# A state-space block with a routed expert layer: softplus worked out in place in the PSUM slots of its projections, decay columns zeroed once

## The chip, the core and the metric

The kernel runs on one core of a Trainium2 chip. The metric is the time of one execution on the device in microseconds, the median of several runs. In profile rows PE is TensorE (PEld its weight loads), DVE is VectorE, ACT is ScalarE, POOL is GpSimd, and SP issues most of the DMAs.

## The reference, cut to what matters

The input is x of shape (4, 256, 256) with a context of (4, 256, 128). Each of the 4 batches goes through a selective state-space model over its 256 positions, with 256 channels of 16 states, is gated by silu of the normalised x, and is added to x; then each position goes through the two best of 8 experts, and their mean is added.

```python
u = _silu(conv(in_proj(ctx)) + conv_b)
x_dbl = einsum('ke,bel->bkl', x_proj_w, u)           # 8 rows dt_lo, 16 rows B, 16 rows C
delta = softplus(einsum('er,brl->bel', dt_proj_w, dt_lo) + dt_proj_b)
A = -exp(A_log)
state = state * exp(delta * A) + (delta * u) * B      # for each position l, starting at zero
y = sum_n(state * C) + D * u
x = x + tanh(g_xattn) * (y * silu(layernorm(x)))
out = x + tanh(g_ffn) * mean(top 2 of relu(layernorm(x) @ expert_w + expert_b))
```

Softplus is computed as relu(v) + ln(1 + e) with e = exp(-|v|), and with a correction for what the addition 1 + e rounds away.

## The kernel before

**Tiling.** Channels and states of a batch make 4096 rows, 8 steps of 512 rows; a step has four strips of 128 rows (partitions) and 256 positions. Two strips fill one PSUM bank of 512 columns. One such half step is "bank m", m from 0 to 63, 16 for each batch. For each m, TensorE spreads delta and delta * u from 32 channels onto 128 rows (`spread_unit(m)`, L1067: one matmul into `du_ps`, a ring of 3, and one into `delta_ps`, a ring of 2); ScalarE takes the exponentials (`exp_delta(m)`, L632, two instructions of 128x256, into the ring `da` of 4); VectorE multiplies `du_ps` by the repeated B (`make_dbu`, L843, called the mult below) and runs the recurrence over the bank (`scan`, L852). For every second m GpSimd multiplies the states by C (`scale_states`, L581, 128x1024), and TensorE sums them over the 16 states into `y_ps` (L1109, L1111). The scan runs over two strips in one instruction. At the first column of each strip the state has to start anew, so `delta_of` writes 1e30 into column 0 of `vals[:, 0]` (L834); the exponential of that is 0, and the decay there is 0. `a_neg` is kept at -1e-27 or below for this.

**Who waits for whom.** The spread of bank m+2 stands in TensorE's turn m. It needs the scan of bank m-1 to be done (`scanned`), and its second matmul the exponentials of bank m (`da_ready`). VectorE's turn m is the mult of bank m+1, the scan of bank m, then the tasks of m. ScalarE's turn m is the exponentials of bank m+2, then the tasks of m. Every engine executes its instructions in program order.

**Tasks.** All else is a task with a bank: the tables `PREPARE` (for batch b, relative to its first bank) and `FINISH` (for batch b, relative to the first bank of the next one), and `bank_of` for the 16 expert units of a batch. For each of batches 1 to 3: `dt_lo`, `b_rep`, `c_rep` (TensorE projects u, ScalarE copies), `dt0` and `dt1` (TensorE projects dt, ScalarE takes abs and relu), `soft` (ScalarE: exp, 1 +, ln), `delta` (VectorE), `high`, `mid` (ScalarE) and `rest`, `low` (GpSimd), which split the values into three bf16 parts. SP sends the parts to HBM and back into `stack`, from which TensorE spreads them (`turn_parts`, queued behind `low`). After a batch: `gate`, `yt`, `residual`, `normalize`, `xt`, `logits`, `choose`, then 16 expert units (two tiles of 8), whose relus ScalarE takes and whose sums GpSimd makes.

**Slots.** The results of all projections, transposes and expert units go into `work`, two PSUM slots taken in turn (`order`, `open_slot`). A slot is free again when its reader has signalled `work_free`. TensorE waits in program order for a slot, and with it all that is queued behind.

## Time and profile before

| | before |
|---|---|
| median of 3 runs (lowest to highest) | 203.67 us (203.58 to 204.61) |
| the profiled execution | 203.65 us |
| its span, first to last instruction | 201.9 us |
| TensorE matmuls, busy | 173.3 us (86%) |
| VectorE, busy | 175.1 us (87%) |
| ScalarE, busy | 127.7 us (63%) |
| GpSimd, busy | 120.4 us (60%) |
| mean granted TensorE clock | 0.89 of 2.4 GHz |

Times of rows are microseconds from the first instruction. A busy engine need not be the one that the others wait for, and which engine that is changes with the stage. The stages are: loads, input projection and convolution to about 20 us; banks 0 to 30 without experts to about 98 us; banks 31 to 63 with the experts of batches 0 to 2 beside them to about 168 us; the rest of the experts after that.

### The profile page before, as it was taken

What the parts mean: (1) busy time and instruction counts of PE and PEld (TensorE: products, weight loads), DVE (VectorE), ACT (ScalarE), POOL (GpSimd) and SP (SyncE); (2) the same over time, 40 slices, a digit from 0 to 9 for tenths busy, and PEclk for the clock granted to TensorE, in tenths of its full rate; (3) what the DMA queues carried; (4) which work ended last, traced back from release to release, by engine and by line L of the source; (5) the groups of instructions that cost most, each with busy time, mean ns of one, the idle gap of its engine ahead of it and who ended that gap; (6) DMA issues with size and microseconds to landing.
All of it is one profiled execution on the core that took longest, in us unless ns stands there. A gap on an engine that the chain in (4) does not pass through costs nothing.

```text
span 201.9 us, 3015 instructions
## 1 busy us (share of the span) xinstructions
PE 173.3 (86%) x984; PEld 100.3 (50%) x984; DVE 175.1 (87%) x300; ACT 127.7 (63%) x282; POOL 120.4 (60%) x95
## 2 busy tenths in 40 slices
PE   7799996159854998997999879999999999989993
PEld 6268861024220123542656437466565765677761
DVE  0596799997999999989999979988898886699994
ACT  2379569998973461968387576756568474244552
POOL 0050429649971966988099999999989592200000
PEclk9999997558965555995799999999999999999999
DMA  5900244932711003050010407600000000001120
GB/s 185 340 28 3 64 118 116 322 113 65 198 52 29 23 12 96 0 156 0 3 55 0 106 1 193 173 0 0 0 3 2 0 0 5 0 26 40 38 81 28
DMA packets 18368, 13.49 MB, mean 67 GB/s; under 512 B 1864, under 2 KB 17712, under 8 KB 18224
## 3 DMA queue, kind: packets, MB, share of 16 engines
q1 hardware_dynamic: 17024, 12.19, 20.4%
q10 hardware_dynamic: 1328, 1.10, 1.8%
q8 instruction: 8, 0.13, 0.3%
q14 instruction: 8, 0.07, 0.1%
HBM read 9.08 MB, written 4.19 MB: 66 GB/s over the span
## 4 chain that ended last, share of the span: by engine, by line
PE 33%; DVE 27%; issue 18%; POOL 14%; ACT 4%; DMA 2%; POOLq 1%; SPq 0%; DVEq 0%; ACTq 0%
PE work L1154 10%; DVE state L852 9%; POOL state L581 8%; DVE du_ps L843 5%; PE work L1051 4%; PE y_ps L1111 4%; PE du_ps L1067 3%; DVE conv L806 3%; PE delta_ps L1067 2%; ACT da L632 2%; DVE sp_rest L823 2%; DVE x L969 2%; DMA ctx<-ctxt 2%; DVE relus L921 2%; PE du_ps L1035 2%
## 5 line engine op out<-in xcount | busy, mean ns | idle before, releaser
L581 POOL TENSOR_TENSOR state<-state,c_rep 128x1024 f32<-128x1024 f32 x31 | 73.2, 2369 | 20.2 <-DVE state L852 20.1
L852 DVE TENSOR_TENSOR_SCAN state<-da,du_ps 128x512 f32<-128x512 f32 x64 | 77.3, 1208 | 0.3 <-ACT da L632 0.3
L1154 PE MATMUL work<-ew,xnt 128*128 128x256 f32 x256 | 64.6, 385 | 0.4
L632 ACT ACTIVATE da<-delta_ps,a_neg 128x256 f32<-128x256 f32 x128 | 53.0, 471 | 18.1 <-PE delta_ps L1067 14.4
L843 DVE TENSOR_TENSOR du_ps<-du_ps,b_rep 128x512 f32<-128x512 f32 x64 | 43.6, 681 | 7.9 <-PE du_ps L1067 6.5
L1154 PEld LDWEIGHTS work<-ew,xnt 128*128 128x128 f32 x256 | 44.6, 193 | 9.8 <-DVE relus L921 2.0
L736 ACT ACTIVATE relus<-work,mask 128x256 f32<-128x256 f32 x50 | 23.7, 473 | 30.1 <-PE work L1154 28.1
L1067 PE MATMUL du_ps<-stack,spread 96*128 96x512 bf16 x60 | 26.1, 435 | 16.9 <-DVE state L852 15.2
L1067 PE MATMUL delta_ps<-stack,spread 96*128 96x512 bf16 x60 | 26.2, 437 | 0.0
L1111 PE MATMUL y_ps<-state,gather 128*32 128x256 f32 x256 | 23.1, 444 | 0.0
L1067 PEld LDWEIGHTS du_ps<-stack,spread 96*128 96x128 bf16 x60 | 6.1, 101 | 33.7 <-DVE state L852 18.7
L499 POOL TENSOR_TENSOR vals_rest<-vals,parts 128x1024 f32<-128x1024 f32 (+1 forms) x5 | 8.7, 1738 | 10.4 <-ACT parts L692 10.4
L1051 PE MATMUL work<-u,w_xp 128*128 128x256 f32 (+1 forms) x48 | 14.4, 430 | 0.0
L1152 PE MATMUL work<-eb_rows,ones 128*128 128x256 bf16 x50 | 13.9, 279 | 0.2 <-ACT xnt L716 0.2
L1111 PEld LDWEIGHTS y_ps<-state,gather 128*32 128x32 f32 x256 | 5.6, 115 | 14.7 <-issue 13.5
L732 ACT ACTIVATE relus<-relus,mask 128x256 f32<-128x256 f32 x14 | 7.1, 509 | 7.0 <-DVE relus L921 7.0
L509 POOL TENSOR_TENSOR parts<-vals_rest,parts 128x1024 bf16<-128x1024 f32 (+1 forms) x5 | 8.7, 1740 | 4.0 <-ACT parts L699 4.0
L806 DVE SCALAR_TENSOR_TENSOR conv<-delta_ps,vec,conv 128x510 f32<-128x510 f32 (+2 forms) x6 | 4.1, 739 | 7.4 <-ACT conv L621 7.3
L1152 PEld LDWEIGHTS work<-eb_rows,ones 128*128 128x128 bf16 x50 | 4.9, 98 | 10.8 <-issue 7.8
L1051 PEld LDWEIGHTS work<-u,w_xp 128*128 128x128 f32 (+1 forms) x48 | 7.3, 164 | 5.7 <-issue 3.8
L1035 PE MATMUL du_ps<-ones 128*128 128x128 bf16 x118 | 8.8, 243 | 1.0 <-POOL ones L474 1.0
L1035 PEld LDWEIGHTS du_ps<-ones 128*128 128x128 bf16 x118 | 8.2, 111 | 2.0 <-POOL ones L474 1.0
(104 smaller groups left out, 209.1 us busy)
## 6 DMA issues: line engine op xcount, KB each, us to landing
turn<-parts SPq DMA_DIRECT2D x9, 256.0 KB, 2.6
stack<-turn SPq DMA_DIRECT2D x18, 128.0 KB, 2.9
ew<-ew_in SPq DMA_DIRECT2D x1, 2048.0 KB, 8.2
xs<-x_in ACTq DMA_DIRECT2D x1, 1024.0 KB, 8.8
out<-x SPq DMA_DIRECT2D x8, 128.0 KB, 1.7
turn<-parts SPq DMA_DIRECT2D x6, 128.0 KB, 1.9
stack<-turn SPq DMA_DIRECT2D x12, 64.0 KB, 2.1
ctx<-ctxt SPq DMA_DIRECT2D x2, 256.0 KB, 5.2
```

The source lines that it names most:

```text
L581: nc.gpsimd.tensor_tensor(strips, strips, c_wide, ALU.mult).then_inc(scaled, 1)
L632: ins = nc.scalar.activation(da[:, m % DA_RING, cols], delta_ps[:, m % 2, cols], ACT.Exp, scale=a_neg[:, at:at + 1])
L736: nc.scalar.activation(relus[:, tile % 2, e * DI:(e + 1) * DI], ps, ACT.Relu, scale=mask[:, b, unit // NE, e:e + 1]).then_inc(free_of("exp ...
L806: ins = nc.vector.scalar_tensor_tensor(out=acc[:, :, lag:], in0=ps[:, :, :L - lag], scalar=v("conv_w", h * DC + DC - 1 - lag), in1=acc[:, ...
L843: nc.vector.tensor_tensor(bank, bank, b_wide, ALU.mult).then_inc(dbu_done, 1)
L852: nc.vector.tensor_tensor_scan(state[:, m // NU % RING, cols], da[:, m % DA_RING, :], du_ps[:, m % DU_RING, :], 0.0, ALU.mult, ALU.add).th ...
L1035: nc.tensor.matmul(du_ps[:, DU_RING - 1, 0:P], ones[:], ones[:], start=True, stop=True)
L1051: ins = nc.tensor.matmul(ps[0:cols.stop - cols.start, :], w_xp[:, h, cols], u[:, b, h, :], start=(h == 0), stop=(h == H - 1))
L1067: return nc.tensor.matmul(bank, spread[:, k, :], stack[:, b % 2, which, strips, :], start=True, stop=True)
L1111: ins = nc.tensor.matmul(y_ps[j * STRIP:(j + 1) * STRIP, h, :], gather[:, k, :], state[:, i % RING, j * L:(j + 1) * L], start=False, stop= ...
L1152: nc.tensor.matmul(ps, ones[:], eb_rows[:, cols], start=True, stop=False)
L1154: ins = nc.tensor.matmul(ps, xnt[:, b, t, k, :], ew[:, k, cols], start=(k == 0 and rows), stop=(k == 1))
```

## The change

Three things change.

**Softplus of batches 1 to 3 in the two slots.** `soft` writes exp(-|v|) into the two slots of `dt0` and `dt1` themselves, over their contents, and VectorE works on in the same place: the three instructions that make delta read and write the slots, and only delta * u goes to `vals`. ScalarE then copies delta from the slots to `vals[:, 0]`, two instructions of 128x256, frees the slots with them, waits for both copies, and goes on with `high` as before. The slots were freed by relu, right behind the projections; now they stay taken from `dt0` until `high`. As the two slots must be slot 0 and slot 1 in that order, `in_slots` swaps tasks where a count is odd. Batch 0 keeps the old form.

**First columns of the decay.** GpSimd zeroes column 0 of each strip of `da` once, the exponentials leave that column out (255 of 256), and the memsets of `vals` and the bound on `a_neg` go.

**Tables.** `PREPARE`, `FINISH`, `UNITS_FROM` and `UNITS_LATE` get other numbers. By bank:

| task | before | after |
|---|---|---|
| batch 1: rest; mid | 5; 7 | 4; 8 |
| batch 2: c_rep; mid; low | 8; 20; 24 | 17; 17; 18 |
| batch 3: c_rep; dt0; dt1; soft | 24; 25; 26; 28 | 33; 26; 26; 26 |
| batch 3: delta; high and rest; mid; low | 30; 31; 36; 38 | 28; 29; 31; 32 |
| batch 0: first expert unit; last | 30; 44 | 31; 45 |
| batch 2: gate | 51 | 50 |

```diff
-    (("dt_lo", -26), ("b_rep", -25), ("c_rep", -24), ("dt0", -23), ("dt1", -22), ("soft", -20), ("delta", -18), ("high", -17), ("rest", -17), ("mid", -12), ("low", -10)),
+    (("dt_lo", -26), ("b_rep", -25), ("c_rep", -15), ("dt0", -22), ("dt1", -22), ("soft", -22), ("delta", -20), ("high", -19), ("rest", -19), ("mid", -17), ("low", -16)),
...
+        def exp_of(b):
+
+            if b == 0:
+                return sp_exp[:]
+            assert order["dt0", b] % WORK == 0 and abs(order["dt1", b] - order["dt0", b]) == 1
+            return work[:, :, 0:L]
...
+            nc.gpsimd.memset(da[:].rearrange("p r (j l) -> p (r j) l", l=L)[:, :, 0:1], 0.0).then_inc(da_zeroed, 1)
...
-                    cols = slice(j * L, (j + 1) * L)
+                    cols = slice(j * L + 1, (j + 1) * L)
...
-                nc.scalar.activation(sp_exp[:, hs], sp_abs[:, hs], ACT.Exp, scale=-1.0).then_inc(sp_exped, 1)
+                e = exp_of(b)[:, hs]
+                nc.scalar.activation(e, sp_abs[:, hs], ACT.Exp, scale=-1.0).then_inc(sp_exped, 1)
...
                 act.wait_ge(vals_done, parcels(b, n))
+                if b:
+                    for h in range(H):
+                        nc.scalar.activation(vals[:, 0, h, :], exp_of(b)[:, h, :], ACT.Copy).then_inc(
+                            free_of(f"dt{h}", b), 1)
+                    await_read(act, "dt0", b)
+                    await_read(act, "dt1", b)
...
-                link(nc.vector.scalar_tensor_tensor(out=sp_rest[:, hs], in0=sp_one[:, hs], scalar=-1.0,
-                                                    in1=sp_exp[:, hs], op0=ALU.add, op1=ALU.subtract))
+                e = exp_of(b)[:, hs]
+                rest = sp_rest[:, hs] if b == 0 else e
+                link(nc.vector.scalar_tensor_tensor(out=rest, in0=sp_one[:, hs], scalar=-1.0, in1=e, op0=ALU.add,
+                                                    op1=ALU.subtract))
                 dve.wait_ge(sp_lned, parcels(b, n))
-                link(nc.vector.tensor_tensor(sp_rest[:, hs], sp_ln[:, hs], sp_rest[:, hs], ALU.subtract))
+                link(nc.vector.tensor_tensor(rest, sp_ln[:, hs], rest, ALU.subtract))
+                delta = vals[:, 0, hs] if b == 0 else e
+                link(nc.vector.tensor_tensor(delta, sp_relu[:, hs], rest, ALU.add))
...
-                link(nc.vector.tensor_tensor(vals[:, 0, hs], sp_relu[:, hs], sp_rest[:, hs], ALU.add))
                 dve.wait_ge(u_done, b + 1)
-                link(nc.vector.tensor_tensor(vals[:, 1, hs], vals[:, 0, hs], u[:, b, hs], ALU.mult))
-
-                nc.vector.memset(vals[:, 0, hs, 0:1], RESET).then_inc(vals_done, 1)
+                nc.vector.tensor_tensor(vals[:, 1, hs], delta, u[:, b, hs], ALU.mult).then_inc(vals_done, 1)
```

ScalarE from the table load behind the gates of z (bank 4) to bank 7, before: `da` are the exponentials, `parts<-vals` is high of batch 1, `parts<-vals_rest` is mid.

```order
L650 ACT_TABLE_LOAD
L632 ACTIVATE da<-delta_ps,a_neg 128x256 x2
L692 ACTIVATE parts<-vals 128x1024
L632 ACTIVATE da<-delta_ps,a_neg 128x256 x2
L654 ACTIVATE dt_lo<-work 8x256
L632 ACTIVATE da<-delta_ps,a_neg 128x256 x2
L699 ACTIVATE parts<-vals_rest 128x1024
```

The same place after:

```order
L670 ACT_TABLE_LOAD
L652 ACTIVATE da<-delta_ps,a_neg 128x255 x2
L715 ACTIVATE vals<-work 128x256 x2
L722 ACTIVATE parts<-vals 128x1024
L652 ACTIVATE da<-delta_ps,a_neg 128x255 x2
L674 ACTIVATE dt_lo<-work 8x256
L652 ACTIVATE da<-delta_ps,a_neg 128x255 x2
L682 ACTIVATE b_rep<-work 128x256
```

The two copies out of the slots come ahead of high, and TensorE's dt_lo projection, whose result L674 copies, waits for the first of them; mid has moved behind b_rep.

VectorE at banks 27 to 30, before: the choice of experts for batch 0 (`top`), mults (L843) and scans (L852), and the softplus of batch 3 (L820 to L834).

```order
L900 MAX_INDEX top_at<-top,logits 128x8 x2
L843 TENSOR_TENSOR du_ps<-du_ps,b_rep 128x512
L852 SCALAR_TENSOR_TENSOR state<-da,du_ps 128x512
L843 TENSOR_TENSOR du_ps<-du_ps,b_rep 128x512
L852 SCALAR_TENSOR_TENSOR state<-da,du_ps 128x512
L843 TENSOR_TENSOR du_ps<-du_ps,b_rep 128x512
L852 SCALAR_TENSOR_TENSOR state<-da,du_ps 128x512
L820 SCALAR_TENSOR_TENSOR sp_rest<-sp_one,sp_exp 128x512
L823 TENSOR_TENSOR sp_rest<-sp_ln,sp_rest 128x512
L830 TENSOR_TENSOR vals<-sp_relu,sp_rest 128x512
L832 TENSOR_TENSOR vals<-vals,u 128x512
L834 MEMSET vals 128x2
```

The same place after (mult L874, scan L883):

```order
L931 MAX_INDEX top_at<-top,logits 128x8 x2
L874 TENSOR_TENSOR du_ps<-du_ps,b_rep 128x512
L883 SCALAR_TENSOR_TENSOR state<-da,du_ps 128x512
L852 SCALAR_TENSOR_TENSOR work<-sp_one,work 128x2x256
L855 TENSOR_TENSOR work<-sp_ln,work 128x2x256
L857 TENSOR_TENSOR work<-sp_relu,work 128x2x256
L865 TENSOR_TENSOR vals<-work,u 128x512
```

Softplus now stands behind the scan of bank 28 and ahead of that of bank 29, two banks earlier; its instructions have an operand in `work` (PSUM), and the memset is gone.

TensorE at bank 30, behind the spread of bank 32, before: the sum of a step (L1109, L1111), expert units (L1152 and L1154), then the spread of bank 33 (L1067).

```order
L1109 MATMUL y_ps<-u,skip 128x256
L1111 MATMUL y_ps<-state,gather 32x256 x4
L1152 MATMUL work<-eb_rows,ones 128x256
L1154 MATMUL work<-ew,xnt 128x256 x2
L1152 MATMUL work<-eb_rows,ones 128x256
L1154 MATMUL work<-ew,xnt 128x256 x2
L1067 MATMUL du_ps<-stack,spread 128x512
L1067 MATMUL delta_ps<-stack,spread 128x512
```

The same place after (spread L1098, expert L1183 and L1185):

```order
L1140 MATMUL y_ps<-u,skip 128x256
L1142 MATMUL y_ps<-state,gather 32x256 x4
L1098 MATMUL du_ps<-stack,spread 128x512
L1098 MATMUL delta_ps<-stack,spread 128x512
L1183 MATMUL work<-eb_rows,ones 128x256
L1185 MATMUL work<-ew,xnt 128x256 x2
```

The two units of bank 30 are gone from there; the first now comes behind the spread of bank 33.

## Rows read from the trace of the kernel before

**Rows 1.** The page, part 1: busy us, share of the span, instructions.
```profile
PE 173.3 (86%) x984; PEld 100.3 (50%) x984; DVE 175.1 (87%) x300; ACT 127.7 (63%) x282; POOL 120.4 (60%) x95
```

**Rows 2.** VectorE in time, banks 8 and 9: start, us, instruction, [idle before <- releaser].
```profile
47.34 0.70 DVE L843 TENSOR_TENSOR du_ps<-du_ps,b_rep 128x512 f32<-128x512 f32 x1 [1.14 <-PE du_ps L1067]
47.95 1.21 DVE L852 TENSOR_TENSOR_SCAN state<-da,du_ps 128x512 f32<-128x512 f32 x1
...
49.66 1.21 DVE L852 TENSOR_TENSOR_SCAN state<-da,du_ps 128x512 f32<-128x512 f32 x1
```

**Rows 3.** VectorE in time: gate of batch 0, mult of bank 28, scan of bank 29.
```profile
73.80 0.69 DVE L860 TENSOR_TENSOR ctx<-y_ps,gate_z 128x512 f32<-128x512 f32 x1 [0.46 <-PE y_ps L1111]
...
87.11 0.70 DVE L843 TENSOR_TENSOR du_ps<-du_ps,b_rep 128x512 f32<-128x512 f32 x1 [0.62 <-PE du_ps L1067]
...
92.15 1.21 DVE L852 TENSOR_TENSOR_SCAN state<-da,du_ps 128x512 f32<-128x512 f32 x1
```

**Rows 4.** TensorE in time: spreads of banks 32, 33 and 34.
```profile
93.51 0.58 PE L1067 MATMUL du_ps<-stack,spread 96*128 96x512 bf16 x1 [0.77 <-DVE state L852]
...
99.07 0.38 PE L1067 MATMUL du_ps<-stack,spread 96*128 96x512 bf16 x1
...
100.50 0.39 PE L1067 MATMUL du_ps<-stack,spread 96*128 96x512 bf16 x1
```

**Rows 5.** TensorE in time: transposes of batch 1, spread of bank 48.
```profile
112.35 0.44 PE L1120 MATMUL work<-ident,ctx 128*128 128x128 f32 x2 [0.97 <-ACT relus L736]
...
120.41 0.41 PE L1128 MATMUL work<-ident,xn 128*128 128x128 f32 x2 [1.23 <-ACT relus L736]
...
129.20 0.38 PE L1067 MATMUL du_ps<-stack,spread 96*128 96x512 bf16 x1
```

**Rows 6.** VectorE in time: softplus of batch 2 and the mult behind it.
```profile
59.33 1.35 DVE L820 SCALAR_TENSOR_TENSOR sp_rest<-sp_one,sp_exp 128x512 f32<-128x512 f32 x1
60.72 0.69 DVE L823 TENSOR_TENSOR sp_rest<-sp_ln,sp_rest 128x512 f32<-128x512 f32 x1
...
62.97 0.70 DVE L843 TENSOR_TENSOR du_ps<-du_ps,b_rep 128x512 f32<-128x512 f32 x1
```

**Rows 7.** VectorE in time: softplus of batch 1 and the mult behind it.
```profile
35.02 1.27 DVE L820 SCALAR_TENSOR_TENSOR sp_rest<-sp_one,sp_exp 128x512 f32<-128x512 f32 x1
36.33 2.72 DVE L823 TENSOR_TENSOR sp_rest<-sp_ln,sp_rest 128x512 f32<-128x512 f32 x1
...
40.54 0.69 DVE L843 TENSOR_TENSOR du_ps<-du_ps,b_rep 128x512 f32<-128x512 f32 x1
```

**Rows 8.** GpSimd in time: two multiplies by C, merged.
```profile
33.39 5.10 POOL L581 TENSOR_TENSOR state<-state,c_rep 128x1024 f32<-128x1024 f32 x2
```

**Rows 9.** ScalarE in time: exponentials of bank 7, then high of batch 1.
```profile
44.05 0.84 ACT L632 ACTIVATE da<-delta_ps,a_neg 128x256 f32<-128x256 f32 x2
44.77 1.05 ACT L692 ACTIVATE parts<-vals 128x1024 bf16<-128x1024 f32 x1
```

**Rows 10.** TensorE in time: spread of bank 8; dt_lo, spread of bank 9, b_rep.
```profile
42.50 0.58 PE L1067 MATMUL du_ps<-stack,spread 96*128 96x512 bf16 x1 [6.22 <-DVE state L852]
...
45.15 1.84 PE L1051 MATMUL work<-u,w_xp 128*8 128x256 f32 x4
46.92 0.39 PE L1067 MATMUL du_ps<-stack,spread 96*128 96x512 bf16 x1
...
47.36 1.03 PE L1051 MATMUL work<-u,w_xp 128*128 128x256 f32 x4
```

**Rows 11.** Busy us by stretch: PE, PEld, DVE, ACT, POOL; then PEclk, DMA share, GB/s.
```profile
33.15:46.80 13.65, 6.46 (x20) 1.89 (x20) 12.58 (x14) 13.29 (x24) 8.51 (x6) 0.50 0.56 185
...
80.94:91.18 10.24, 9.40 (x60) 4.75 (x58) 9.45 (x18) 8.20 (x22) 9.15 (x6) 1.00 0.27 77
91.18:98.00 6.82, 5.53 (x19) 2.49 (x20) 6.72 (x9) 3.97 (x9) 4.05 (x8) 0.50 0.00 0
98.00:201.80 103.80, 95.74 (x572) 62.15 (x570) 90.47 (x167) 60.99 (x138) 64.21 (x49) 1.00 0.13 37
```

38 lines of the change are left out of this document (25 added, 13 removed).

## The prediction

> **What bounds the kernel now.** I read the page first, then the idle times with their releasers, then the instructions of each engine in order of time. The page shows two engines nearly always busy, TensorE (PE) 86% and VectorE (DVE) 87% [rows 1]; which of them sets the pace changes on the way. Below, "bank m" is one turn of the loops, 0 to 63; a batch has 16 of them; "at bank m" says in whose turn a task is written.
>
> From bank 8 on VectorE has almost no gaps until the transposes of xn at bank 40. A bank costs it 1.71 us (scans at 47.95 and 49.66), and it waits 1.14 us at bank 9's mult, 0.46 for the gate of batch 0 and 0.62 before bank 28's mult [rows 2, 3]. From 93.51 TensorE works without a pause, because the expert matmuls begin. Between there and 129.20 it stands still for only 0.97 and 1.23 us and a gap of about 0.2 [rows 4, 5]. At 129.20 the scan of bank 45 releases it, and from there to the tail it is the bound. So what counts is when TensorE gets to 129.20: what is won ahead of it reaches the end one for one, and what only lets VectorE run ahead of TensorE does not.
>
> **The change part by part.** The terms are made against the profiled execution, which took 203.65 us (201.9 of span and 1.8 around it), 0.02 us from the median of the runs shown.
>
> *Softplus in the two slots.* For batch 2 the five VectorE instructions take from 59.33 to the next mult at 62.97, 3.64 us; the first takes 1.35 us, one of the same size behind it 0.69 [rows 6]. For batch 1 they take 5.52 us (35.02 to 40.54), of which the second takes 2.72, until a pair of GpSimd multiplies ends at 38.49 [rows 7, 8]. These instructions read two operands from SBUF. A mult reads one from PSUM and one from SBUF, writes PSUM, and takes 0.70 us at 47.34, 0.69 or 0.70 in the other rows [rows 2, 6, 7]. The four instructions that remain are of that second kind: 0.74 (a little over a mult, for the three-operand form), 0.70, 0.70, and 0.60 for the last, behind which no wait stands any more, with links of 0.04 between: 2.8 us. So 0.85 us is saved for batch 2 or 3, and 2.7 for batch 1.
>
> The SBUF page of the Trainium skill, "SBUF — State Buffer" (Who interferes with whom), says that a VectorE instruction with two SBUF inputs contends with a GpSimd instruction that reads SBUF, and that one with at most one such input does not; the trace agrees (2.72 us against 0.69). Against the change speaks the skill's "VectorE: DVE Perf Modes" (The TRN2 errata): 120 cycles of fixed cost where the source is PSUM, 58 where it is SBUF. By it the four instructions would cost an estimated 0.26 us more per batch, and the forecast would be 0.5 us higher; the rows do not bear it out, 0.70 us for the PSUM form and 0.69 for the SBUF form.
>
> What the three savings are worth:
> - Batch 1: nothing. The scan of bank 7 needs the exponentials that ScalarE starts at 44.05, behind its block of gates and table loads, and ends at 44.89 [rows 9]. That block covers whatever VectorE has saved.
> - Batch 2: 0.85, since VectorE is the bound.
> - Batch 3: counted below, as its place changes.
>
> *The slots are now held until ScalarE's "high".* ScalarE gets two more copies of 128x256 (two instructions of that size take 0.72 us from the start of the first to what follows, 44.05 to 44.77 [rows 9]) and a wait: some 0.8 us ahead of each high. In batches 2 and 3 that lies in its waits for delta_ps and is free (other bound: 0.8 us each). In batch 1 it is not. The next user of a slot is the dt_lo projection of batch 2, at bank 6 on TensorE; the spreads of banks 9 and 10 are queued behind it, and VectorE behind those. The first copy ends at about 44.77 + 0.36, so dt_lo starts at 45.2; before, it started at 45.15 [rows 10]. The start is the same; what TensorE does ahead of it is not. Before, TensorE was released at 42.50 by the scan of bank 5, worked on without a pause, and its clock went from the low level (0.50, 1.2 GHz) to the high one at 46.80 [rows 10, 11]. Now that scan is 2.7 us earlier, the same work is done by 42.5, and TensorE stands idle for 2.7 us until 45.2. I take the rise as late by as much, at 49.5. Then the spread of bank 9 takes 0.8 us where it took 0.44 (46.92 to 47.36), the b_rep projection twice what it took [rows 10], bank 10's spread lands at 50.0, and the scan of bank 9 starts at 50.6, not 49.66: **+0.95**. Bounds: 0 (the clock rises as before) and 1.3 (it rises after bank 10's spread).
>
> *c_rep.* It must wait for the slots, so in batch 2 it goes from bank 8 to bank 17 (nearly 2 us of TensorE at the low clock, in VectorE's bound stretch: caught up within three banks, 0 to +0.2) and in batch 3 from bank 24 to bank 33. Without it, and with dt0 moved to bank 26, the 0.62 us before bank 28's mult go; but dt1 now waits for a slot that VectorE's choose frees, and that gives back a little at bank 29: **-0.5** (-0.4 to -0.7). The c_rep of batch 2 fills a pause of TensorE, which may bring the high clock ahead of the gate of batch 0 and take its wait: **-0.45** (0 to -0.46) [rows 3]. In the new place of batch 3's c_rep TensorE is the bound: **+0.85**, by the like instruction of 1.03 us at 47.36 less its overlap with the next [rows 10].
>
> *Delta of batch 3 ahead of the scan of bank 29, and experts from bank 31.* Before, the spread of bank 32 ran at 93.51, behind the scan of bank 29 (92.15), and the softplus of batch 3 came two banks later, so that TensorE did expert units beneath it [rows 3, 4]. Now it lies at bank 28, ahead of the scan that releases that spread, and no expert is ready: **+2.8** on the moment when TensorE's long stretch begins, all exposed. ScalarE does dt0, dt1 and soft in one piece at bank 26; its result is ready about when VectorE gets there (0, up to +0.5).
>
> *Other moves.* Batch 3's mid was ahead of an expert's relu on ScalarE and held up the second transpose of yt by 0.97 us; that of xt waited 1.23 us, and there GpSimd's chain was late [rows 5]. With mid at bank 31 and VectorE ahead of TensorE I expect 0.45 us for each (the size of the gate's wait), and no gap at the end: **-1.5** (-2.4 to 0). Start of the program: two memsets and a link less on VectorE, **-0.1**. The first column no longer computed is one element in 256, nothing; GpSimd's memset of `da` lies in its wait for the first loads, nothing. The gate of batch 2 one bank earlier waits for a sum of TensorE, but TensorE is the bound there: nothing.
>
> **The sum.** To the end of the scan of bank 29: -0.1 + 0.95 - 0.85 - 0.45 - 0.5 + 2.8 = +1.85. From there to TensorE's 129.20: +0.85 - 1.5 = -0.65. Together +1.2: 204.8 us. That takes the low clock at the start of the long stretch to last as long as before (93.51 to 98.00 at 0.50 [rows 4, 11]), as TensorE again comes from a pause. Bounds of this: -1.7 (no low clock; then the scans hold it) and +1.2.
>
> **The rivals.**
> 1. *The clock helps, and the gain arrives (faster).* If the high level is there when b_rep starts (47.4), the +0.95 goes. If it also holds over the softplus of batch 3, TensorE is held only by the scan of bank 31, which ends at 97.7, and has 30.0 us left from there: 28.7 (100.50 to 129.20), +0.85, two units of 0.98 (99.07 to 100.50 less a pair of spreads [rows 4, 10]), -1.5. That is 127.7, so -1.5 and 202.2 us. For it: the pause at 45.2 is under 3 us. Against: before, the clock fell at 91.18 with less of a pause than now [rows 11]. With only one of the two, 203.1 to 203.9.
> 2. *The low clock reaches the chain of batch 0 (slower).* Transpose, logits, dt0, dt1 and the spread of bank 29 now stand in one line ahead of VectorE's bank 29, and c_rep no longer stands before them. They are five pieces of 0.44 to 0.86 us (the spread and projection of [rows 10]), 2.6 in all; at the low level they take 2.6 more, of which VectorE's place covers 0.7: +1.9, so 206.7. It decides by whether the clock is high when the transposes of batch 0's xn run, as it was from 80.94 to 91.18 [rows 11].
> 3. *The change does not do what it says:* the VectorE instructions stay stretched over GpSimd's work, twice 0.65 (1.35 less a plain one): 206.1.
>
> **How the numbers follow.** Forecast 204.8 (204.1 to 205.6) 0.38; rival 1 in full 0.25, in part 0.20; rival 2 0.12; rival 3 0.05. A measurement here can tell about 0.5%, 1.0 us: faster is below 202.65, slower above 204.7. Faster gets most of rival 1 in full and a little of the part, 0.24; within 0.5%, the rest of rival 1 and two fifths of the forecast, 0.37; slower, three fifths of the forecast with rivals 2 and 3, 0.39. The range of 8 in 10 cuts the outer ends of rivals 1 and 2: 201.9 to 206.2. Within it the forecast's own is 204.1 to 205.6.
>
> **What would show it.** In the new trace: four VectorE instructions of 0.7 us with GpSimd busy beside them, 2.8 us in all; bank 7's scan near 45 all the same; dt_lo of batch 2 at 45.2 behind a pause of nearly 3 us, and the clock's rise after 49; the mult behind batch 2's softplus within 0.3 us of 62.97; TensorE idle for nearly 4 us before the spread of bank 32, which starts near 95.3; the spread of bank 48 near 130.4, and the tail as it was from there. The forecast is wrong if the clock is high at 47.4 or over the softplus of batch 3, or if it is VectorE that holds TensorE between 100 and 129 us.

## The result and the profile after

The changed kernel takes 205.32 us, the median of 6 runs (204.32 to 206.98); the kernel before, beside it, 203.31 us (202.19 to 204.61). The ratio is 1.011, 95% interval 1.0075 to 1.0148: slower by about 1%. Forecast were 204.8 and a range of 201.9 to 206.2. The profiled execution took 205.12 us, its span is 203.3. Ratios, here and below, leave out executions in a second, slower state that some fall into: one of e4's twelve, three of e12's six (its trace is of one of them), and two of the eleven of the kernel before beside e9 to e12.

Loading ends at different times in different executions: the scan of bank 1 starts at 28.77 in the trace of before, at 28.33 after, and in the experiments anywhere from 27.70 (e3) to 30.08 (e4) with the same code ahead of it. So **places are given from the scan of bank 1**, with a plus sign, and the difference is split there:

| stretch | before | after | difference | predicted |
|---|---|---|---|---|
| start to scan of bank 1 | 28.77 | 28.33 | -0.44 | -0.1 |
| scan of bank 1 to scan of bank 9 | 20.89 | 22.07 | +1.18 | +0.95 |
| scan 14 to scan 15 (softplus of batch 2) | 5.38 | 4.49 | -0.89 | -0.85 |
| scan 20 to scan 21 (gate of batch 0) | 2.88 | 2.30 | -0.58 | -0.45 |
| scan 26 to scan 28 | 5.16 | 5.50 | +0.34 | -0.5 |
| scan 28 to scan 29 (softplus of batch 3) | 1.71 | 4.50 | +2.79 | +2.8 |
| scan 29 to spread of bank 48 | 37.05 | 36.14 | -0.91 | -0.65 |
| sum | | | +1.49 | +1.2 |

From the scan of bank 1 to the spread of bank 48 the changed kernel is 1.92 us longer, close to the 2.0 of the medians. The 0.44 us of loading lies well within the scatter above. Whether a part of it belongs to the change is open, as there is one trace of the kernel before.

The page, parts 1 and 2, of the changed kernel (it answers to [rows 1]; each digit of PEclk is a fortieth of the span):

```profile
PE 172.0 (85%) x984; PEld 101.0 (50%) x984; DVE 171.1 (84%) x295; ACT 129.9 (64%) x288; POOL 120.3 (59%) x96
...
PEclk9999996556957699955599999999999999999999
```

VectorE has 4 us less to do and the kernel is slower. VectorE in order of time (start, us, instruction, idle before it and what ended that) at batch 1, then the mult behind the softplus of batch 2, the gate of batch 0 and the mult of bank 29:

```profile
34.58 0.67 DVE L852 SCALAR_TENSOR_TENSOR work<-sp_one,work 128x512 f32<-128x512 f32 x1
35.28 0.70 DVE L855 TENSOR_TENSOR work<-sp_ln,work 128x512 f32<-128x512 f32 x1
36.01 0.69 DVE L857 TENSOR_TENSOR work<-sp_relu,work 128x512 f32<-128x512 f32 x1
36.74 0.69 DVE L865 TENSOR_TENSOR vals<-work,u 128x512 f32<-128x512 f32 x1
37.35 0.69 DVE L874 TENSOR_TENSOR du_ps<-du_ps,b_rep 128x512 f32<-128x512 f32 x1
...
44.63 1.22 DVE L883 TENSOR_TENSOR_SCAN state<-da,du_ps 128x512 f32<-128x512 f32 x1 [3.18 <-ACT da L652]
...
62.85 0.69 DVE L874 TENSOR_TENSOR du_ps<-du_ps,b_rep 128x512 f32<-128x512 f32 x1
...
73.11 0.67 DVE L891 TENSOR_TENSOR ctx<-y_ps,gate_z 128x512 f32<-128x512 f32 x1
...
89.43 0.70 DVE L874 TENSOR_TENSOR du_ps<-du_ps,b_rep 128x512 f32<-128x512 f32 x1 [1.23 <-PE du_ps L1098]
```

Softplus takes 2.77 us where it took 5.52 [rows 7], and the scan of bank 7 waits 3.18 us for ScalarE: that saving is lost whole. The mult behind batch 2's softplus is where [rows 6] have it within 0.12, and the gate waits no more [rows 3]. TensorE in order of time: dt_lo of batch 2, spread of bank 9, b_rep, then dt1 of batch 3, the spreads of banks 32, 33 and 34, the waits of the transposes of yt and xt, and the spread of bank 48 (they answer to [rows 4, 5, 10]):

```profile
44.95 1.86 PE L1082 MATMUL work<-u,w_xp 128*8 128x256 f32 x4 [2.77 <-ACT vals L715]
46.74 0.61 PE L1098 MATMUL du_ps<-stack,spread 96*128 96x512 bf16 x1
...
47.57 1.91 PE L1082 MATMUL work<-u,w_xp 128*128 128x256 f32 x4
...
87.67 1.19 PE L1089 MATMUL work<-dt_lo,w_dt 8*128 8x256 f32 x2 [0.79 <-DVE logits L924]
...
95.90 0.59 PE L1098 MATMUL du_ps<-stack,spread 96*128 96x512 bf16 x1 [2.85 <-DVE state L883]
...
98.71 0.61 PE L1098 MATMUL du_ps<-stack,spread 96*128 96x512 bf16 x1
...
101.08 0.38 PE L1098 MATMUL du_ps<-stack,spread 96*128 96x512 bf16 x1
...
113.15 0.44 PE L1151 MATMUL work<-ident,ctx 128*128 128x128 f32 x2 [0.35 <-ACT relus L766]
...
121.23 0.41 PE L1159 MATMUL work<-ident,xn 128*128 128x128 f32 x2 [0.44 <-ACT relus L766]
...
130.68 0.38 PE L1098 MATMUL du_ps<-stack,spread 96*128 96x512 bf16 x1
```

And busy time by stretch, with the granted clock behind the five engines (it answers to [rows 11]):

```profile
42.50:45.00 2.50, 0.05 (x1) 0.08 (x2) 0.37 (x1) 2.49 (x5) 0.00 (x0) 0.50 0.00 0
45.00:49.00 4.00, 4.00 (x10) 1.93 (x11) 2.46 (x3) 2.97 (x7) 2.70 (x2) 0.50 0.25 70
50.00:56.00 6.00, 4.76 (x36) 1.49 (x36) 6.00 (x8) 5.73 (x14) 4.87 (x3) 1.00 0.50 129
88.00:95.50 7.50, 4.84 (x16) 0.97 (x15) 6.17 (x11) 6.30 (x14) 3.41 (x7) 0.50 0.00 1
96.00:100.00 4.00, 4.00 (x16) 1.62 (x16) 3.81 (x6) 1.06 (x3) 4.00 (x2) 0.50 0.23 66
```

TensorE pauses for 2.77 us until ScalarE has read the first slot, comes back at 1.2 GHz and stays there until 49.5 (before, until 46.8). Its clock falls again at 87.0 (before, 91.18), so dt1 takes 1.19 us and the mult of bank 29 waits 1.23 us. After the pause of 2.85 us ahead of the spread of bank 32 it is low until 100.7. In the page's row PEclk these are the stretches of 5.

### The profile page after: what moved, and what is told of

Read it like the earlier page. It is cut to its first block, busy times and chain, and to the rows that moved or that the text cites. A ratio compares the mean times of both kernels' runs of the same rounds, so it can differ in the third digit from the quotient of the medians.

```text
span 203.3 us, 3016 instructions
## 1 busy us (share of the span) xinstructions
PE 172.0 (85%) x984; PEld 101.0 (50%) x984; DVE 171.1 (84%) x295; ACT 129.9 (64%) x288; POOL 120.3 (59%) x96
## 4 chain that ended last, share of the span: by engine, by line
PE 39%; DVE 27%; issue 13%; ACT 10%; POOL 7%; DMA 2%; POOLq 1%; SPq 0%; DVEq 0%; ACTq 0%
PE work L1185 16%; DVE state L883 11%; DVE du_ps L874 5%; POOL state L599 4%; PE du_ps L1098 4%; PE y_ps L1142 4%; ACT da L652 3%; PE delta_ps L1098 3%; DVE conv L836 3%; PE work L1082 3%; PE work L1183 2%; ACT gate_z L667 2%; DMA ctx<-ctxt 2%; DVE x L1000 2%; DVE relus L952 2%
## 5 line engine op out<-in xcount | busy, mean ns | idle before, releaser
L883 DVE TENSOR_TENSOR_SCAN state<-da,du_ps 128x512 f32<-128x512 f32 x64 | 77.3, 1209 | 3.2 <-ACT da L652 3.2
L652 ACT ACTIVATE da<-delta_ps,a_neg 128x255 f32<-128x255 f32 x128 | 53.0, 470 | 19.0 <-PE delta_ps L1098 15.1
L1185 PE MATMUL work<-ew,xnt 128*128 128x256 f32 x256 | 64.3, 383 | 0.4
L874 DVE TENSOR_TENSOR du_ps<-du_ps,b_rep 128x512 f32<-128x512 f32 x64 | 43.7, 682 | 10.8 <-PE du_ps L1098 9.5
L1185 PEld LDWEIGHTS work<-ew,xnt 128*128 128x128 f32 x256 | 44.5, 193 | 10.1 <-DVE relus L952 2.0
L1098 PE MATMUL du_ps<-stack,spread 96*128 96x512 bf16 x60 | 26.1, 436 | 17.4 <-DVE state L883 15.4
L1098 PE MATMUL delta_ps<-stack,spread 96*128 96x512 bf16 x60 | 26.0, 433 | 0.2 <-ACT da L652 0.2
L1098 PEld LDWEIGHTS du_ps<-stack,spread 96*128 96x128 bf16 x60 | 6.2, 104 | 32.9 <-DVE state L883 17.3
L1142 PE MATMUL y_ps<-state,gather 128*32 128x256 f32 x256 | 21.8, 421 | 0.0
L1082 PE MATMUL work<-u,w_xp 128*128 128x256 f32 (+1 forms) x48 | 15.1, 447 | 3.5 <-ACT vals L715 2.8
L1183 PE MATMUL work<-eb_rows,ones 128*128 128x256 bf16 x50 | 14.0, 279 | 0.2 <-ACT xnt L746 0.2
L1082 PEld LDWEIGHTS work<-u,w_xp 128*128 128x128 f32 (+1 forms) x48 | 8.2, 182 | 9.2 <-issue 6.5
L1183 PEld LDWEIGHTS work<-eb_rows,ones 128*128 128x128 bf16 x50 | 4.9, 98 | 10.2 <-issue 6.9
```

Source lines behind the costliest of these rows:

```text
L652: ins = nc.scalar.activation(da[:, m % DA_RING, cols], delta_ps[:, m % 2, cols], ACT.Exp, scale=a_neg[:, at:at + 1])
L874: nc.vector.tensor_tensor(bank, bank, b_wide, ALU.mult).then_inc(dbu_done, 1)
L883: nc.vector.tensor_tensor_scan(state[:, m // NU % RING, cols], da[:, m % DA_RING, :], du_ps[:, m % DU_RING, :], 0.0, ALU.mult, ALU.add).th ...
L1082: ins = nc.tensor.matmul(ps[0:cols.stop - cols.start, :], w_xp[:, h, cols], u[:, b, h, :], start=(h == 0), stop=(h == H - 1))
L1098: return nc.tensor.matmul(bank, spread[:, k, :], stack[:, b % 2, which, strips, :], start=True, stop=True)
L1142: ins = nc.tensor.matmul(y_ps[j * STRIP:(j + 1) * STRIP, h, :], gather[:, k, :], state[:, i % RING, j * L:(j + 1) * L], start=False, stop= ...
```

## The experiments

All times are medians; ratios are to the kernel before, run beside them on the same chip, with 95% intervals. Places from the scan of bank 1:

| kernel | scan 9 | scan 28 | spread 32 | spread 48 | median us | ratio |
|---|---|---|---|---|---|---|
| before | 20.89 | 61.67 | 64.74 | 100.43 | 203.31 | 1 |
| changed | 22.07 | 61.71 | 67.57 | 102.35 | 205.32 | 1.011 (1.0075 to 1.0148) |
| e8, operands in SBUF | 21.46 | 61.78 | 67.63 | 103.01 | 204.89 | 1.005 (1.001 to 1.010) |
| e1, batch 1 old | 21.07 | 59.97 | 65.93 | 100.20 | 203.93 | 1.004 (1.001 to 1.007) |
| e2, filled ahead of dt_lo | 20.43 | 59.34 | 65.30 | 99.99 | 203.10 | 1.000 (0.997 to 1.003) |
| e3, filled ahead of spread 32 | 22.09 | 61.72 | 67.58 | 100.79 | 203.82 | 1.003 (0.999 to 1.006) |
| e9, both filled | 20.43 | 59.34 | 65.31 | 98.23 | 200.95 | 0.990 (0.984 to 0.995) |
| e4, batch 3 old | 21.38 | 60.17 | 63.23 | 98.76 | 202.89 | 0.998 (0.995 to 1.001) |
| e5, order alone | 20.35 | 60.89 | 66.73 | 101.53 | 204.41 | 1.003 (0.998 to 1.008) |
| e6, first columns alone | 20.94 | 61.64 | 64.71 | 100.20 | 202.75 | 0.993 (0.990 to 0.997) |
| e7, batch 2 alone in slots | 21.45 | 60.34 | 63.41 | 98.92 | 201.48 | 0.988 (0.984 to 0.992) |
| e10, e7 with mid and low earlier | 20.99 | 59.59 | 62.65 | 104.28 | 207.51 | 1.018 (1.012 to 1.025) |
| e11, e10 filled ahead of spread 8 | 19.65 | 59.48 | 62.54 | 104.36 | 206.14 | 1.012 (1.006 to 1.018) |
| e12, e10 with batch 1 in slots | 22.10 | 61.64 | 64.71 | 106.56 | 207.74 | 1.014 (1.006 to 1.021) |

The medians of the kernel before, beside each group, were 202.99 (e1 to e4), 204.10 (e5 to e8) and 203.42 (e9 to e12), so ratios, not medians, compare across groups. A place comes from one execution and shows the mechanism; a ratio shows the sum.

### Where the operands lie

```diff
-                return work[:, :, 0:L]
+                return sp_exp[:]
...
-                rest = sp_rest[:, hs] if b == 0 else e
+                rest = sp_rest[:, hs]
-                delta = vals[:, 0, hs] if b == 0 else e
+                delta = vals[:, 0, hs] if b == 0 else sp_rest[:, hs]
```

> The changed kernel in everything (order, slots held until ScalarE's two copies), but the intermediates of the softplus of batches 1 to 3 lie in SBUF and not in the slots: the same four VectorE instructions, with two SBUF operands each. It tests alone whether it is the place of the operands that made them 0.7 us under GpSimd's work. Theory: in batch 1 one or more of them is stretched again (2.7 us for one in the kernel before), which costs nothing; in batch 2 the first takes about 1.35 us again, +0.65 in VectorE's bound stretch; in batch 3 GpSimd is idle then, +0 to 0.1. End +0.6 against the changed kernel: ratio 1.012 to 1.015. Rival (the number of instructions was the gain, not where they read): all at 0.7 us, end as the changed kernel, 1.009 to 1.011.

VectorE of this kernel in order of time, at batch 1, 2 and 3:

```profile
35.20 1.39 DVE L852 SCALAR_TENSOR_TENSOR sp_rest<-sp_one,sp_exp 128x512 f32<-128x512 f32 x1
36.63 2.72 DVE L855 TENSOR_TENSOR sp_rest<-sp_ln,sp_rest 128x512 f32<-128x512 f32 x1
...
60.08 1.35 DVE L852 SCALAR_TENSOR_TENSOR sp_rest<-sp_one,sp_exp 128x512 f32<-128x512 f32 x1
61.46 0.69 DVE L855 TENSOR_TENSOR sp_rest<-sp_ln,sp_rest 128x512 f32<-128x512 f32 x1
...
91.86 0.67 DVE L852 SCALAR_TENSOR_TENSOR sp_rest<-sp_one,sp_exp 128x512 f32<-128x512 f32 x1
```

GpSimd of this kernel in order of time:

```profile
33.70 5.10 POOL L599 TENSOR_TENSOR state<-state,c_rep 128x1024 f32<-128x1024 f32 x2
...
58.53 2.35 POOL L599 TENSOR_TENSOR state<-state,c_rep 128x1024 f32<-128x1024 f32 x1 [0.29 <-DVE state L883]
...
96.51 2.35 POOL L599 TENSOR_TENSOR state<-state,c_rep 128x1024 f32<-128x1024 f32 x1 [3.19 <-DVE state L883]
```

With the order, the slots and the instructions kept, two SBUF operands bring back 2.72 and 1.35 us; from scan 14 to scan 15 it is 5.17 against 4.49, +0.68 for the +0.65 expected. The stretch comes from the place of the operands, not from the number of instructions. Where no large multiply of GpSimd runs, at batch 3, the SBUF form takes 0.67, as the PSUM form does.

The sum does not show it. The ratio, 1.005 (1.001 to 1.010), is below the 1.012 to 1.015 expected and not above that of the changed kernel. The spread of bank 48 is 0.66 later than in the changed kernel, but that this is near +0.65 is luck: at the scan of bank 28 e8 is level with it (+61.78 and +61.71), since its clock rose 2.1 us earlier and scan 9 comes 0.61 earlier; and 0.60 is lost behind the scan of bank 29, where its clock rose 1.3 us later.

### What holding the slots of batch 1 costs

e1 frees the slots of batch 1 at the relu again (batches written as a set, `SLOTTED`):

```diff
+SLOTTED = (2, 3)
...
-                if b == 0:
+                if b not in SLOTTED:
                     nc.scalar.activation(sp_relu[:, h, :], ps, ACT.Relu, bias=v("dt_b", h)).then_inc(
```

> The changed kernel, with the softplus of batch 1 alone taken back to its old form (operands in SBUF, the two slots freed by the relu); batches 2 and 3 stay in the slots, all places in the order stay. The theory of the prediction: the slot wait ahead of dt_lo of batch 2 (TensorE idle for 2.77 us until 44.95) goes, TensorE works on without it, its clock rises at 46 to 47 instead of about 49.4, and the scan of bank 9 starts at 49.3 to 49.6 instead of 50.40. From there the gain should reach the end nearly whole: 204.3, ratio to the kernel before 1.006. VectorE's softplus of batch 1 is 5.5 us again, and that costs nothing. Rival theory (the place of the clock's rise has nothing to do with the pause, or later waits give the gain back): scan of bank 9 at 50.3 or later, or the end within 0.3 us of the changed kernel's 205.3.

e2 leaves the wait and fills it:

```diff
+                    if NU * i + n == 6:
+                        pe.wait_ge(scanned, 7)
+                        for _ in range(25):
+                            nc.tensor.matmul(du_ps[:, 9 % DU_RING, 0:P], ones[:], ones[:], start=True, stop=True)
```

> The changed kernel, with 25 extra bf16 matmuls of 128x128x128 on TensorE in its pause ahead of dt_lo of batch 2 (from the end of the scan of bank 6, about 42, until at most 44.9); their result goes to a buffer that is overwritten before it is read. Nothing else is moved; the wait for the slot is still there. If what the pause costs is the clock, as the prediction says: dt_lo still starts at 44.95, but the granted clock is up by then or soon after, the spread of bank 9 and b_rep take half, the scan of bank 9 starts at 49.4 to 49.6 instead of 50.40, and the end is 0.8 to 1.0 earlier: 204.4. If it is the wait itself: scan of bank 9 at 50.4, end 205.3.

TensorE of e2 in order of time, and below it busy time by stretch:

```profile
42.53 2.26 PE L1214 MATMUL du_ps<-ones 128*128 128x128 bf16 x25
45.35 1.02 PE L1082 MATMUL work<-u,w_xp 128*8 128x256 f32 x4 [0.56 <-ACT vals L715]
46.31 0.39 PE L1098 MATMUL du_ps<-stack,spread 96*128 96x512 bf16 x1
```

```profile
42.50:45.00 2.50, 2.29 (x29) 2.09 (x25) 0.00 (x0) 2.47 (x5) 0.00 (x0) 0.70 0.00 0
45.00:49.00 4.00, 3.65 (x22) 1.63 (x22) 3.46 (x4) 3.91 (x11) 2.29 (x2) 1.00 0.23 66
```

dt_lo starts where it did, 16.6 us behind the scan of bank 1 (45.35 less 28.74; changed kernel 44.95 less 28.33), still released by ScalarE. But its clock is up, dt_lo takes 1.02 us for 1.86, and the scan of bank 9 comes 1.64 us earlier, more than the 1.0 expected and earlier than in the kernel before. So the wait costs nothing in itself; what it costs is the clock. In e1 the scan comes exactly 1.00 us earlier, as expected. Both gain more than expected by the end, 2.15 and 2.36 us at the spread of bank 48. Of that 0.74 lies at banks 27 and 28: the clock falls 4.2 and 5.1 us behind the scan of bank 26 instead of 2.5, dt1 is ahead of the fall (0.67 us for 1.19), and scan 26 to scan 28 takes 4.76, not 5.50. This part can't be put down to the slot wait: e5 (below) has no such wait, its clock falls 2.5 us behind the scan of bank 26 too, and it takes 5.50 there.

e12 puts batch 1 into the slots of another base, e10 (below):

```diff
-SLOTTED = (2,)
+SLOTTED = (1, 2)
-    (("dt_lo", -16), ("b_rep", -16), ("c_rep", -15), ("dt0", -14), ("dt1", -14), ("soft", -14), ("delta", -12), ("high", -11), ("rest", -11), ("mid", -9), ("low", -8)),
+    (("dt_lo", -16), ("b_rep", -16), ("c_rep", -15), ("dt0", -14), ("dt1", -14), ("soft", -14), ("delta", -12), ("high", -11), ("rest", -12), ("mid", -8), ("low", -8)),
```

> The version with batch 2 alone in the slots and mid and low earlier, with batch 1 in the slots as well (its rest, high, mid in the changed kernel's order). The only difference is what the change does to batch 1. Theory of the prediction: VectorE's softplus of batch 1 shrinks from 5.3 to 2.8 us and this is lost at the scan of bank 7; TensorE then stands idle for 2.7 us until ScalarE has read the slots, its clock rises later or not at all by 49, and the scan of bank 9 comes 0.6 to 1.0 later (+22.1 instead of +21.45): median 0.6 to 1.2 above the version without it. Rival (that price was an accident of one execution): no difference over 0.3 us.

The scan of bank 9 comes at +22.10, as expected, and 1.11 us behind that of e10; the spread of bank 48 comes 2.28 us later. The ratios, 1.014 (1.006 to 1.021) and 1.018 (1.012 to 1.025), show no loss. That of e12 rests on three executions, and so the run decides nothing on the sum.

### What moving batch 3 costs

e4 takes batch 3 back:

```diff
+SLOTTED = (1, 2)
...
-    (("dt_lo", -26), ("b_rep", -25), ("c_rep", -15), ("dt0", -22), ("dt1", -22), ("soft", -22), ("delta", -20), ("high", -19), ("rest", -19), ("mid", -17), ("low", -16)),
+    (("dt_lo", -26), ("b_rep", -25), ("c_rep", -24), ("dt0", -23), ("dt1", -22), ("soft", -20), ("delta", -18), ("high", -17), ("rest", -17), ("mid", -12), ("low", -10)),
-UNITS_FROM = (15, 14, 10, 14)
+UNITS_FROM = (14, 14, 10, 14)
-UNITS_LATE = (8, 0, 0, 0)
+UNITS_LATE = (0, 0, 0, 0)
```

> The changed kernel, with batch 3 alone taken back: its softplus in the old form, its tasks at their old places (c_rep at bank 24, softplus on VectorE behind the scan that releases the spread of bank 32), expert units from bank 30 again. Batches 1 and 2 stay in the slots. By the prediction's sum this takes away +2.8 and +0.85 and gives back the waits of yt and xt (-1.5 lost) and the wait at bank 28 (-0.5 lost): the spread of bank 32 at about 93.7, the spread of bank 48 at about 129.1, and 203.5 in all, ratio 1.001. Rival (the 2.8 is no cost since TensorE's stretch is bound by something later): the end stays at 205.0 or above.

Scan 28 to scan 29 is 1.71 again and the spread of bank 32 comes at +63.23, 4.3 us earlier than in the changed kernel: 2.8 by the softplus, 0.85 at scans 26 to 28 (4.65), 0.7 at the scan of bank 9 (+21.38), where the clock rose earlier with the same work up to there. The waits of yt and xt are back at 0.98 and 1.23 us. Its spread of bank 48 is 3.6 us ahead, 0.7 of it by that clock, and its ratio is 0.998: moving batch 3 is the dearest part.

e3 leaves it where it is and fills TensorE's pause:

```diff
+                    if NU * i + n == 29:
+                        pe.wait_ge(da_ready, 31)
+                        for _ in range(25):
+                            nc.tensor.matmul(delta_ps[:, 32 % 2, 0:P], ones[:], ones[:], start=True, stop=True)
```

> The changed kernel, with 25 extra bf16 matmuls of 128x128x128 on TensorE in its pause of 2.85 us ahead of the spread of bank 32 (93.0 to 95.9), into a buffer that is overwritten before it is read. The spread still waits for the scan of bank 29, 95.9. The prediction took a low clock at the start of the long stretch as part of what the moved softplus costs (it had 1.7 us on it). If so: the clock is high from 96 on instead of 100.6, spreads of banks 33 and 34 come earlier (at 98 and 99.8 instead of 98.71 and 101.08), TensorE is held by the scan of bank 31 at most, and the end is 1.0 to 1.7 earlier: 203.6 to 204.3. Rival: VectorE's scans hold TensorE there whatever its clock, and the end moves by less than 0.4: 205.0.

TensorE's time by stretch in e3:

```profile
92.50:95.20 2.70, 2.65 (x25) 2.58 (x25) 2.67 (x5) 2.49 (x5) 0.00 (x0) 0.50 0.00 0
95.30:97.00 1.70, 1.70 (x9) 0.85 (x12) 1.70 (x3) 0.67 (x2) 1.70 (x1) 0.60 0.43 127
97.00:101.00 4.00, 4.00 (x31) 2.12 (x32) 4.00 (x6) 2.78 (x6) 4.00 (x3) 1.00 0.04 12
```

The spread of bank 32 does not move (+67.58), the clock is high from 96.7, and the spread of bank 48 comes 1.56 us earlier: 1.0 to 1.7 was expected.

e9 has both fillings:

> The changed kernel with both fillings of TensorE's pauses: 25 extra bf16 matmuls ahead of dt_lo of batch 2 and 25 ahead of the spread of bank 32, results overwritten before they are read. It asks how much of what the change costs is TensorE's clock alone. Places from the scan of bank 1: the spread of bank 48 came at +102.35 in the changed kernel, +99.99 with the first filling, +100.79 with the second, +100.43 in the kernel before. Theory: they add up where the second one finds a low clock (first filling alone: low from 88.3 to 98.5): +99.2 to +99.6, the median 202.2 to 202.8 on a chip where the kernel before has 203.0, ratio 0.995 to 0.999. Rival (the scans hold TensorE once its clock is high): no more than the first filling alone, +99.9 to +100.1, ratio 1.000.

The two add up: -2.26 to the spread of bank 32 as in e2, -1.86 from there to bank 48 (e3: -1.57). The result, 200.95 us and 0.990, is **faster than the kernel before**; the expectation, 0.995 to 0.999, took part of the second gain to be in e2 already. So the low clock behind the two pauses costs 4.1 us by place, more than the whole loss. Not all of it comes with the change. The kernel before also ran at the low level for 4.5 us from the spread of bank 32 on (the changed kernel: 4.8), and with the first filling the scan of bank 9 comes 0.46 us earlier than in the kernel before. What the same fillings would bring there wasn't tried.

### Order, columns, one batch alone

e5 has all tables of the change, with no batch in the slots (`SLOTTED = ()`).

> The changed kernel's order of tasks and its single zeroing of the first columns, but the softplus of every batch in the old form (operands in SBUF, slots freed by the relu). It tells what the slots bring from what the order costs. Start points differ between executions by over a microsecond, so places are given from the scan of bank 1. Theory: no slot wait, scan of bank 9 at +20.9 to +21.1 (changed kernel +22.07, slots in batches 2 and 3 only +21.07); softplus of batch 2 costs 3.65 us on VectorE again (2.78 in the slots, so +0.87 against the version with batches 2 and 3 in the slots) and that of batch 3 about 3.5 (+0.7). So 1.6 us more than that version: about 205.5 in all, ratio to before 1.011. Rival (the slots bring nothing, VectorE's place is made good later): within 0.4 us of that version, ratio 1.003 to 1.006.

Against e1 it loses 0.66 us at batch 2 (5.16 and 4.50 from scan 14 to scan 15) and nothing at batch 3 (4.49 and 4.60 from scan 28 to scan 29), since GpSimd has no multiply there. The slots bring something only beside one. The spread of bank 48 comes 1.33 us behind e1's, for 1.6 expected, but the ratio, 1.003 (0.998 to 1.008), is no higher than e1's, which is what the rival said: by time it is not shown that the slots of batches 2 and 3 bring anything in this order. Its clock rose 16.9 us behind the scan of bank 1, 1.1 us ahead of any other kernel without filling, and how much of its time is owed to that is open. From scan 20 to scan 21 it takes 2.31, so the gain at the gate of batch 0 comes from the order of tasks, not from the slots.

e6 has the kernel before with the first columns zeroed once:

> The kernel before, with one part of the change alone: the first columns of the decay are zeroed once on GpSimd, the exponentials leave them out, and VectorE's memsets of the reset value are gone. Theory: three memsets on VectorE of which those of batches 2 and 3 lie in its chain, and nothing else: 0 to 0.4 us faster, ratio 0.998 to 1.000, softplus of batch 2 shorter by the memset alone (5.38 from scan 14 to scan 15 before, 5.2 to 5.38 now). Rival (the longer or unaligned exponentials of ScalarE, 255 columns from the second on, are slower): slower than before by more than 0.5 us.

The softplus of batch 2 is 0.2 us shorter (5.17 for 5.38 from scan to scan), that of batch 3 too, and one such step is left at the spread of bank 48, -0.23. The ratio, 0.993 (0.990 to 0.997), says more than the trace can account for: the six runs lie within 0.6 us, those of before within 2.7. What holds them together stays open.

e7 adds the slots of batch 2 alone (`SLOTTED = (2,)`). Its c_rep, mid and low stand as in the change; the expectation names c_rep alone:

> The kernel before, with the first columns zeroed once and the softplus of batch 2 alone in its slots (its c_rep at bank 17 for that); batches 1 and 3 and every other place as before. Theory: it has the two gains (-0.87 for the softplus of batch 2, -0.58 for the wait of the gate of batch 0, by the places in the changed kernel) and none of the costs (slot wait at batch 1, softplus of batch 3 ahead of the scan of bank 29). From the scan of bank 1 to the spread of bank 48: 100.4 less 1.4 is 99.0, and the end at 201.6, ratio 0.993. Rival (TensorE's stretch from bank 32 on is bound whatever comes ahead of it, or c_rep at bank 17 costs): ratio 0.997 or more.

201.48 us, the spread of bank 48 at +98.92: as expected in sum, not in each term. -0.88 at batch 2 and -0.57 at the gate are as expected; not expected are +0.56 at the scan of bank 9 (the clock rose at 48.1, not 46.8), -0.52 at scans 26 to 28, and -0.2 at the softplus of batch 3. The ratio, 0.988 (0.984 to 0.992), is better than the 0.993 expected, by about what e6, run beside it, has without a known cause (0.993 for a place of -0.23). Against e6 medians and places agree: 1.27 and 1.28 us earlier. It is the simplest version that beats both the kernel before and the changed one.

### The waits of the transposes

e10 moves mid and low of batch 3, with the gate of batch 2 a bank earlier:

```diff
-    (("dt_lo", -26), ("b_rep", -25), ("c_rep", -24), ("dt0", -23), ("dt1", -22), ("soft", -20), ("delta", -18), ("high", -17), ("rest", -17), ("mid", -12), ("low", -10)),
+    (("dt_lo", -26), ("b_rep", -25), ("c_rep", -24), ("dt0", -23), ("dt1", -22), ("soft", -20), ("delta", -18), ("high", -17), ("rest", -17), ("mid", -15), ("low", -14)),
-          (("gate", 3), ("yt", 4), ("residual", 5), ("normalize", 7), ("xt", 8), ("logits", 9), ("choose", 10)))
+          (("gate", 2), ("yt", 4), ("residual", 5), ("normalize", 7), ("xt", 8), ("logits", 9), ("choose", 10)))
```

> The kernel before with the first columns zeroed once, the softplus of batch 2 alone in its slots, and in addition ScalarE's mid and low of batch 3 at banks 33 and 34 instead of 36 and 38, and the gate of batch 2 one bank earlier. It tests the term of -1.5 for the waits of the transposes of yt and xt. These wait 0.98 and 1.23 us without that move and 0.35 and 0.44 in the changed kernel. Theory: 0.4 each now, so -1.4 from the scan of bank 1 to the spread of bank 48: +97.5 instead of +98.92, the median 1.4 below that of the version without it, ratio to the kernel before 0.981 to 0.984. Rival (the relu of an expert is late for another reason, or mid at bank 33 only moves the wait): +98.6 or later, ratio 0.987 or more.

TensorE of e10 in order of time, then GpSimd of e10:

```profile
109.35 0.44 PE L1155 MATMUL work<-ident,ctx 128*128 128x128 f32 x2 [0.41 <-ACT relus L767]
...
118.44 0.56 PE L1163 MATMUL work<-ident,xn 128*128 128x128 f32 x2 [2.14 <-ACT xn L741]
...
120.11 0.66 PE L1163 MATMUL work<-ident,xn 128*128 128x128 f32 x2 [1.10 <-ACT relus L767]
```

```profile
106.06 2.15 POOL L528 TENSOR_TENSOR parts<-vals_rest,parts 128x1024 bf16<-128x1024 f32 x1
...
115.38 0.73 POOL L590 TENSOR_TENSOR conv<-relus 128x256 f32<-128x256 f32 x1
116.20 0.19 POOL L539 TENSOR_SCALAR var_eps<-moments 128x2 f32<-128x2 f32 x1
```

The wait of yt falls to 0.41 as expected; that of xt grows to 2.14 and 1.10. `low` (2.15 us) now stands in GpSimd's queue ahead of all but one of the expert sums, and the normalisation behind them starts at 116.20, +87.58; in e7 the same instruction starts at +86.22, with `low` behind it, though e10 was 0.75 us ahead at the scan of bank 28. TensorE's clock then falls at 118.6 and stays low until 128.9, and 5.4 us are lost at the spread of bank 48 against e7, for 1.4 expected as a gain. This cause is read from the queues; no run moves `low` alone. The changed kernel has `low` (102.83) ahead of the first expert sum. Its experts also start a bank later, so that GpSimd makes two expert sums ahead of the normalisation, where e7 and e10 have it make three and the adding up of the tile (0.73 us). Which of the two spares it the wait is open.

e11 fills TensorE's pause of 6 us ahead of the spread of bank 8 in e10:

```diff
+                    if NU * i + n == 5:
+                        pe.wait_ge(da_ready, 7)
+                        for _ in range(50):
+                            nc.tensor.matmul(delta_ps[:, 8 % 2, 0:P], ones[:], ones[:], start=True, stop=True)
```

> The version with batch 2 alone in the slots and mid and low earlier, with 50 extra bf16 matmuls of 128x128x128 on TensorE in its pause of 6.2 us ahead of the spread of bank 8 (35.5 to 41.7), results overwritten before they are read. If TensorE's low clock behind that pause delays VectorE: the clock is high at 41.7, the scan of bank 9 comes at +20.4 from the scan of bank 1 instead of +21.45, and the end up to 1.0 earlier, ratio to the version without it 0.995 to 0.998. If it does not (ScalarE's exponentials are what scan 7 waits for, and TensorE is ready in time): scan of bank 9 no earlier, end within 0.3.

The scan of bank 9 is 1.34 us earlier, more than expected, and 0.1 of it is left at scan 28: the clock falls at 50.4 instead of 53.8, and VectorE waits 0.80 us for TensorE at the mult of bank 13, where e10 has no wait. The spread of bank 48 comes no earlier (+104.36 and +104.28), and the times overlap (204.89 to 207.19 against 205.81 to 207.99). Here the filling bought nothing, since the clock did not stay up over what was bound.

## Why the prediction was right or wrong

The sum was 1.2 us and the profiled executions differ by 1.47; the median came 0.5 us above the forecast, inside its own range. That is closer than the account deserves. The medians side by side differ by 2.0, more than the forecast's own range allows (+0.4 to +1.9), and the time fits because the kernel before ran 0.36 us faster beside the changed one than when the forecast was made. From the scan of bank 1 on, 1.3 was forecast and 1.92 measured, and the 0.6 that is missing is the 0.84 by which the fourth step below is off, less 0.2 that the others give back. By step:

- **Batch 1 saves nothing:** right. VectorE's softplus is 2.75 us shorter, and the scan of bank 7 is at 44.63.
- **Slot wait, +0.95:** right in mechanism, +1.18 by place. dt_lo at 44.95 behind a pause of 2.77 us, the rise at 49.5. e1 gives exactly 1.00, and e2 shows that it is the clock.
- **Softplus of batch 2, -0.85, and the gate, -0.45:** right (-0.89, -0.58). e8 shows the reason given for the first: two SBUF operands beside a multiply of GpSimd bring back 0.68; the other 0.21 is what e6 gains at the same place without the memset. For the second the clock was high from 70.0 on, ahead of the gate, as the prediction had it (before, from 80.9), and e5 has the same gain without the slots; that c_rep alone brings it was not tried. That VectorE with two SBUF inputs contends with a GpSimd instruction that reads SBUF is what the Trainium skill says in "SBUF — State Buffer" (Who interferes with whom), and e8 agrees. The larger fixed cost with a PSUM source that the Trainium skill has in "VectorE: DVE Perf Modes" (The TRN2 errata) does not show here: 0.67 to 0.70 us with PSUM, 0.67 to 0.69 with SBUF.
- **Banks 26 to 28, -0.5 (-0.4 to -0.7): wrong, +0.34.** This is the term that failed: "dt1 now waits for a slot that VectorE's choose frees, and that gives back a little at bank 29". The 0.62 us at bank 28 went, the wait of 0.79 us for the slot came, and dt1 and the spread behind it ran at the low clock. With the high clock (e1, e2) it is -0.40, the edge of the bound; the rest, 0.74, is the part of rival 2 (the low clock reaches the chain of batch 0) that came true. It follows how soon behind the scan of bank 26 the clock falls: 2.5 us in the changed kernel and e5 (5.50 from scan 26 to scan 28), 3.4 in e8 (5.22), 4.2 and 5.1 in e1 and e2 (4.76). What sets that moment stays open.
- **Softplus of batch 3, +2.8:** right, +2.79, and e4 takes it back. The spread of bank 32 starts at 95.90 for 95.3; TensorE's pause ahead of it is 2.85 us, not nearly 4.
- **c_rep +0.85, transposes -1.5, low clock as long as before:** in sum right, -0.91 for -0.65. The waits are 0.35 and 0.44 (0.45 each was expected), together 1.41 shorter than before; the other terms of this stretch were not measured one by one. The clock is low for 4.8 us from the spread of bank 32 on (before, 4.5), and e3 gives the price of that, 1.56 (bound -1.7). e10 shows that an earlier mid and low do not bring the -1.5 by themselves: it hangs on what stands in GpSimd's queue ahead of the normalisation, which the prediction did not look at.
- **Start, -0.1:** -0.44 in this pair of executions, within the scatter of the loads, so neither right nor wrong.
- **Rival 1, the clock helps:** not in the changed kernel. Made by hand in e9, it takes the spread of bank 48 2.20 us ahead of the kernel before, for the 1.5 worked out for it.

## What to carry to other kernels

An engine that becomes faster lengthens the pause of the engine that waits with it for a third; look at what clock TensorE comes back with, for as much can be lost there as was saved (here filling two pauses of 2.8 won 4.1 us, though a part of that low clock was there before the change). Of a change with three sites, count each alone: one softplus was hidden, one gained 0.9 us, one was moved onto the path for 2.8, and the version with the middle one alone is the faster. And of a step that is moved, check its place on every queue it uses: in e10, with `low` four banks earlier on GpSimd, 5.4 us went for 1.4 expected as a gain.
